# Attention couples with the guard's product in a score bank, early output products, and normalisations without products on zeros

### Which function is being tuned?

```python
x = x + proj(softmax(q k^T * scale + mask) v)      # per head, after a normalisation of x
# L1_xattn: 16 heads of 64, queries from 512 tokens, keys and values from 512 tokens + 77 context tokens
# L2_xattn:  8 heads of 64, the same with rotated context keys
# L3_attn:  16 heads of 64, causal; a core makes the output of its own 256 tokens only
```

### What was edited?

1. keep_warm in the normalisations gets counts of 0 (unused names go).
2. The guard's product goes to bank 1, the odd score bank. It waits for the maxima alone, no longer for the inverts. The first score of an odd head waits for the copies of the guard before it.
3. The context's maxima are written to columns 400 on of the score bank in PSUM instead of to SBUF, and the score bank is released after the minimum.
4. Output products of the couples but the last two and of tiles 0 to 2 ("early": 18 in L1_xattn, 6 in L2_xattn, 12 in L3_attn) are issued among the steps of the last iteration, in banks 0, 1 and 7; tile 3 uses bank 3. The rest follow as before.
5. The pairs of couple 1 use banks 7, 6, 5, and each waits only for its own kind of couple 0. The last v product goes to bank 4 and behind guard 0. The divide step stands behind the guard, which on VectorE is the place it had.

```diff
-WARM_NORM, WARM_NORM_AGAIN, WARM_FEATURES, WARM_SCORE, WARM_END, WARM_OUT = 8, 8, 2, 2, 8, 3
-WARM_ROPE, WARM_OPERANDS = 8, 4
+WARM_NORM, WARM_NORM_AGAIN, WARM_FEATURES = 0, 0, 0
...
+        self.early = [(c, i) for c in range(last - 1) for i in range(min(self.tiles, 3))]
...
-        steps += values + early + [("guard", 0)]
+        steps += values[:-1] + early + [("guard", 0)] + values[-1:]
...
-                slots[places[-1] + 1 if I > 2 else 3].append(("divide", g - 1))
+            if g == last:
+                for n, (c, i) in enumerate(self.early):
+                    slots[1 + n * (2 * I - 1) // len(self.early)].append(("early", c, i))
...
+            if g:
+                steps.append(("divide", g - 1))
             steps.append(("value", g, I - 1))
...
-        return self.sub.core.ps[:, (7, 6, 5)[self.kinds.index(kind)] if g == 0 else 7, :]
+        return self.sub.core.ps[:, (7, 6, 5)[self.kinds.index(kind)] if g <= 1 else 7, :]
...
-        if g:
+        if g == 1:
+            e.wait_ge(s["low"], 2 * self.pair_job(kind, 0) + 2)
+        elif g:
             e.wait_ge(s["low"], 2 * self.pair_job(kind, g))
...
-        return self.sub.core.ps[:, 2 + n % 3, :]
+        return self.sub.core.ps[:, 4 if n == len(self.halves) - 1 else 2 + n % 3, :]
...
+        if t == self.score_tiles[0] and h % 2 and h > 1:
+            e.wait_ge(s["guarded"], h - 1)
...
-            out = co.max_ctx[:, n % 2, :]
-            e.tensor_reduce(out, bank[:, 0:self.tiles * 80].rearrange("p (i k) -> p i k", k=80)[:, :, 0:NC], AX.X,
-                            ALU.max, negate=True).then_inc(s["maximum"], 1)
-            e.wait_ge(s["maximum"], n + 1)
-            e.tensor_tensor(g, g.bitcast(F32), out, ALU.min).then_inc(s["guard_ready"], 1)
+            out = bank[:, 400:400 + self.tiles]
+            link(e.tensor_reduce(out, bank[:, 0:self.tiles * 80].rearrange("p (i k) -> p i k", k=80)[:, :, 0:NC], AX.X,
+                                 ALU.max, negate=True))
+            e.tensor_tensor(g, g.bitcast(F32), out, ALU.min).then_inc(s["maximum"], 1)
...
-        if self.ctx:
-            e.wait_ge(s["guard_ready"], 2 * g + 2)
-        else:
-            e.wait_ge(s["maximum"], self.score_count(g))
-        if g >= 2:
-            e.wait_ge(s["inverted"], self.tiles * (g - 1))
-        elif g == 1:
-            e.wait_ge(s["guarded"], 2)
+        e.wait_ge(s["maximum"], self.score_count(g))
         for i in range(self.tiles):
-            last = e.matmul(co.ps[:, 6, i * 128:i * 128 + 128], co.guard_narrow[:, g % 2, i, :], co.quad("identity_r"),
+            last = e.matmul(co.ps[:, 1, i * 128:i * 128 + 128], co.guard_narrow[:, g % 2, i, :], co.quad("identity_r"),
                             start=True, stop=True, skip_group_check=True)
...
+    def early_tensor(self, e, g, i):
+
+        s, last = self.sub.s, self.couples - 1
+        if (g, i) == self.early[0]:
+            e.wait_ge(s["weighed"], last - 1)
+        if (g, i) == (0, 1):
+            e.wait_ge(s["guarded"], self.heads)
+        self.out_product(e, g, i)
```

More of the change, by code:

```diff
@@ L410 @@
             "ka_scalar", "ka_moved", "ka_pool", "keep_loaded", "keep_turned", "keep_ready"],
-    wide=["ctx_ready", "ones_filled", "pair_projected", "ctx_rotated", "values_made", "values_kept", "guard_ready", "sums_made",
+    wide=["ctx_ready", "ones_filled", "pair_projected", "ctx_rotated", "values_made", "values_kept", "sums_made",
           "inverted", "weighed", "step_p", "picked", "own_ready", "own_features"],
@@ L2264, in guard_scalar @@
             row = 64 + 32 * part
-            e.activation(co.q_low[64:65, self.q_cols(2 * g + part)], co.ps[row:row + 1, 6, 0:self.nq], ACT.Copy)\
+            e.activation(co.q_low[64:65, self.q_cols(2 * g + part)], co.ps[row:row + 1, 1, 0:self.nq], ACT.Copy)\
                 .then_inc(s["guarded"], 1)
@@ L2273, in expo_tensor @@
         else:
[L2274 removed]
+            e.wait_ge(s["values_kept"], len(self.halves) - 1)
         if i == 0:
@@ L2337, in value_tensor @@
         e.wait_ge(s["probs"], 2 * n + 2)
+        if n == 0:
+            e.wait_ge(s["values_kept"], len(self.halves))
         if i == 0 and g >= 2:
@@ L2403, in tensor @@
                 self.sum_tensor(e, step[1])
+            elif kind == "early":
+                self.early_tensor(e, step[1], step[2])
     def scalar(self, e):
@@ L2446, in gpsimd, with out_bank, out_product @@
                 added += self.expo_gpsimd(e, step[1], step[2], step[3])
+    def out_bank(self, i):
+        return self.sub.core.ps[:, (0, 1, 7, 3)[i], 0:128]
+    def out_product(self, e, g, i):
+        co, w, last = self.sub.core, self.sub.w, self.couples - 1
+        return e.matmul(self.out_bank(i), co.o[:, g * N + i * 128:g * N + i * 128 + 128], w("wo")[:, g * 128:g * 128 + 128],
+                        start=g == 0, stop=g == last and "bo" not in self.sub.at, skip_group_check=True)
+    def early_tensor(self, e, g, i):
[5 more added lines that the diff above has]
+        self.out_product(e, g, i)
     def output_tensor(self, e):
@@ L2453, in output_tensor @@
         e.wait_ge(s["weighed"], last)
-        for g in range(last + 1):
+        for g in range(last):
             for i in range(self.tiles):
-                if g == last:
-                    e.wait_ge(s["weighed"], last + i + 1)
-                ins = e.matmul(co.ps[:, i, 0:128], co.o[:, g * N + i * 128:g * N + i * 128 + 128],
-                               w("wo")[:, g * 128:g * 128 + 128], start=g == 0, stop=g == last and "bo" not in self.sub.at,
-                               skip_group_check=True)
-                if g == last:
-                    if "bo" in self.sub.at:
-                        ins = e.matmul(co.ps[:, i, 0:128], co.c("ones")[:, 0:128], w("bo"), start=False, stop=True,
-                                       skip_group_check=True)
-                    ins.then_inc(s["out"], 1)
+                if (g, i) not in self.early:
+                    self.out_product(e, g, i)
+        for i in range(self.tiles):
+            e.wait_ge(s["weighed"], last + i + 1)
+            ins = self.out_product(e, last, i)
+            if "bo" in self.sub.at:
+                ins = e.matmul(self.out_bank(i), co.c("ones")[:, 0:128], w("bo"), start=False, stop=True,
+                               skip_group_check=True)
+            ins.then_inc(s["out"], 1)
     def output_vector(self, e, link, into):
@@ L2471, in output_vector @@
             e.wait_ge(s["out"], i + 1)
-            link(e.tensor_tensor(into[:, i, :], into[:, i, :], co.ps[:, i, 0:128], ALU.add))
+            link(e.tensor_tensor(into[:, i, :], into[:, i, :], self.out_bank(i), ALU.add))
 def wide_sublayer(core, load_next, clear, key, number, norm, wide, **kinds):
```

7 lines of the change are left out of this document (3 added, 4 removed).

### What did one profiled run look like?

How to read it: one execution, slowest core, us unless ns; L and a number is a source line. 1 busy time by engine, 2 the same in 40 slices (tenths; PEclk the granted TensorE clock), 3 DMA queues, 4 the chain that set the end, 5 groups by cost and what they waited for, 6 DMA issues and landing times. The chain is left out here.

```text
span 913.3 us, 11184 instructions; the slowest of 8 cores (903.4 to 913.3 us)
## 1 busy us (share of the span) xinstructions
PE 783.3 (86%) x3924; PEld 457.5 (50%) x3939; DVE 480.6 (53%) x1056; ACT 387.3 (42%) x709; POOL 240.4 (26%) x334
## 2 busy tenths in 40 slices
PE   1999788889987898899987989878898888789888
PEld 0665435655423444444454546534445465567467
DVE  2545463676716676767545334466654554442443
ACT  1345442453665554444423654444441442321342
POOL 1120000022103385555610000125551253331100
PEclk9799977988999998988999999998999985766789
DMA  5000210020000000000011001000002100002300
GB/s 142 1 1 1 96 36 0 8 86 1 1 1 26 1 0 1 1 0 1 1 41 41 1 13 50 10 1 0 1 1 95 35 1 1 1 1 79 118 1 6
DMA packets 3345, 20.60 MB, mean 23 GB/s; under 512 B 653, under 2 KB 1114, under 8 KB 2522
## 3 DMA queue, kind: packets, MB, share of 16 engines
q1 hardware_dynamic: 3290, 19.89, 6.6%
HBM read 19.75 MB, written 0.13 MB: 22 GB/s over the span
## 5 line engine op out<-in xcount | busy, mean ns | idle before, releaser
L2302 ACT ACTIVATE v<-ps 128x512 f32<-128x512 f32 (+2 forms) x152 | 83.2, 562 | 98.6 <-PE ps L2285 63.2
L2241 DVE TENSOR_REDUCE guard_narrow<-ps 128x1 fp32r<-128x512 f32 (+1 forms) x128 | 80.7, 651 | 84.2 <-PE ps L2216 46.8
L1451 ACT ACTIVATE v<-ps 128x512 f32<-128x512 f32 (+2 forms) x137 | 87.8, 678 | 61.7 <-PE ps L1392 59.5
L2284 PE MATMUL ps<-q_high,k_both 128*128 128x512 f32 (+4 forms) x184 | 91.7, 499 | 3.9 <-issue 2.2
L2330 POOL TENSOR_TENSOR p<-p,v 128x512 f32<-128x512 f32 (+1 forms) x68 | 84.8, 1273 | 6.2 <-ACT v L2302 4.6
L2344 PE MATMUL ps<-v 128*64 128x512 f32 (+5 forms) x368 | 83.4, 556 | 0.1
L1480 DVE TENSOR_REDUCE guard_narrow<-ps 128x2 fp32r<-128x1024 f32 (+4 forms) x68 | 63.4, 970 | 30.4 <-PE ps L1355 29.9
L1392 PE MATMUL ps<-q_units,k_pads 128*128 128x512 f32 (+4 forms) x256 | 74.4, 386 | 2.7 <-ACT v L1451 2.3
L2373 DVE RECIPROCAL sums<-ps 128x128 f32<-128x128 f32 x64 | 59.0, 938 | 30.0 <-PE ps L2360 19.9
L2285 PE MATMUL ps<-q_low,k_high 65*128 65x512 f32 (+4 forms) x184 | 74.3, 404 | 0.0
L522 PE MATMUL ps<-idle,identity_b 128*128 128x512 bf16 x207 | 61.9, 440 | 14.4 <-PEq L1923 4.6
(11 more groups left out here) (381 smaller groups left out, 1396.2 us busy)
## 6 DMA issues: line engine op xcount, KB each, us to landing
v<-in_L_ffn_gate_up SPq DMA_DIRECT2D x1, 2816.0 KB, 16.3
weights_odd<-in_L_ffn SPq DMA_DIRECT2D x1, 2135.0 KB, 9.8
weights_odd<-in_L_attn SPq DMA_DIRECT2D x1, 2113.0 KB, 8.2
weights_odd<-in_L_xattn SPq DMA_DIRECT2D x1, 2050.0 KB, 10.1
weights_odd<-in_L_ffn SPq DMA_DIRECT2D x1, 1540.0 KB, 8.1
weights_odd<-in_L_xattn SPq DMA_DIRECT2D x1, 1359.0 KB, 7.7
weights_odd<-in_L_attn_g SPq DMA_DIRECT2D x1, 912.5 KB, 5.1
weights_even<-in_L_attn_l SPq DMA_DIRECT2D x1, 896.5 KB, 5.2
```

Of the source, the lines that this page charges most:

```text
L1451: e.activation(out, src, ACT.Exp, scale=self.scale).then_inc(s["probs"], 1)
L2241: e.tensor_reduce(g[:, t:t + 1], bank[:, 0:m], AX.X, ALU.max, negate=True).then_inc(s["maximum"], 1)
L2284: e.matmul(bank, co.k_both[:, k], co.q_high[:, qc:qc + m], start=True, stop=False, skip_group_check=True)
L2302: e.activation(self.probs(n)[0:keys, 0:m], co.ps[0:keys, 2 + n % 2, 0:m], ACT.Exp, scale=self.scale)\
```

### How long did it take before?

| | |
|---|---|
| times of 3 runs | 912.62, 915.52, 937.79 us, median 915.52 |
| the profiled execution | 915.16 us, of which the span of its slowest core 913.3 us |
| spans of the eight cores | 903.4 to 913.3 us |
| mean granted TensorE clock by core | 0.890 to 0.902 of full speed |

### Did it help?

Faster: a run takes 4.4% less time than it did.

| | before | after |
|---|---|---|
| median of the runs | 914.07 us (4 runs) | 873.21 us (4 runs: 872.16, 872.53, 873.89, 916.34) |
| ratio after to before, 95% interval | | 0.9558 (0.952 to 0.9597) |
| profiled execution, span of its slowest core | 915.16, 913.3 us | 872.16, 870.4 us |
| spans of the cores | 903.4 to 913.3 us | 862.6 to 870.4 us |
| granted clock by core | 0.890 to 0.902 | 0.888 to 0.897 |

The 916.34, in which one die ran at a lower clock than the other, and a 937.79 among the four of before stand in the medians and not in the ratio. A second timing of the same kernel later (six runs) gave 873.46 us and 0.9532 (0.9481 to 0.9583).

A forecast was written before the change was run, and what follows sets the result against it. TensorE was taken as the bound nearly everywhere, held by waits at the guard product and low clock after them. Terms 17.7 - 2.4 + 3.0 + 34 - 18 = 34.3 us off 915.16 gave 881; range 860 to 910, own forecast 865 to 898.

The forecast's parts named there:

- L1_xattn, waits and clock: Couples of L1_xattn: shorter guard waits and full clock save 17.7 us (bounds 9 and 19).
- early products, L1_xattn: Last couple of L1_xattn grows by 4.2 us, the tail gives back 1.8: net 2.4 us lost.
- L2_xattn, early products in it: L2_xattn: 2.6 us of waits and 1.8 of clock saved, 1.4 lost to early products: 3.0 saved.
- L3_attn: L3_attn: guard waits of 2.95 us go and the clock stays full; 34 us saved.
- other starts: Starts of the wide attentions (couple 1's own pair banks, late v product): taken as 0 us.
- normalisations: 13 normalisations without products on zeros: 8 us saved, 26 lost to low clock; net 18 lost (bounds -12 and +31).
- The waits: Guard product: no wait in L3_attn, about 0.4 us left in L1_xattn, minimum at 0.2 us beside GpSimd.
- Rival C: L1_xattn: the minimum still waits for GpSimd and couples stay as they were; 899 us, chance 0.08.
- Rival A: L3_attn stays at half clock, its couples having small products; 915 us, with part of the clock 900; chance 0.19.
- Rival B: Normalisations: pauses without products on zeros cost nothing; 855 us, chance 0.13.
- rival D: Clock stays low after the normalisations, 13 sublayers lose 5 us each instead of 2; 920 us, chance 0.08.

The follow-up runs named there:

- experiment 5: Changed kernel with the 8, 8 and 2 products on zeros put back in the normalisations; 863.87 us, ratio 0.9399.
- experiment 4: Kernel before the change with only the normalisations' products on zeros taken out; 938.7 us, ratio 1.021.
- exp. 6: Changed kernel without early output products, all standing behind the sum again; 870.24 us, ratio 0.9525.
- exp. 7: Changed kernel with the wide attentions' starts as before (couple 1's pairs in bank 7, last v product ahead of guard 0); 880.37 us, ratio 0.9613.
- experiment 1: Changed kernel with the context's maxima written to SBUF again, so the minimum reads SBUF; 901.4 us, ratio 0.9791.
- experiment 3: Kernel before the change with 12 products on zeros ahead of the wait for the inverts, in L3_attn alone; 890.97 us, ratio 0.9736.
- experiment 10: Changed kernel with products on zeros back in all normalisations but L3_xattn and L3_ffn, early output products in L3_attn only; 861.06 us, ratio 0.9336.

### Why was the prediction right, and where its terms were off?

The forecast was 881.0, the time is 873.2, inside the narrow range of 865 to 898. The sum gave 34.3 us; the medians by sublayer give 42.5. In experiment 5, without the normalisations' edit, the three wide sublayers gain 18.3, 4.1 and 37.4, together 59.7. The edit's price is what is missing from it in the 42.5: 15.6 in the other sublayers and 1.6 in these three, 17.2. The direct comparisons agree once the cores at 0.81 are left out: 18.1 by experiment 5, 17.9 by experiment 4.

| term | forecast | measured |
|---|---|---|
| L1_xattn, waits and clock | 17.7 | 18.4 from guard 0 to guard 7 (139.7 to 121.3) |
| early products, L1_xattn | -2.4 | -1.9 (exp. 6) |
| L2_xattn, early products in it | +3.0 | +4.1 |
| L3_attn | +34 | +37.4 (35.7 with the normalisation's edit) |
| other starts | 0 | +2.5 (exp. 7); 0.2 and 1.0 of it are in the two rows above |
| normalisations | -18 | -17.2 by sublayers; -18.1 (exp. 5) and -17.9 (exp. 4) on the cores that never stood at 0.81; by times -14.5 and -19 |

- **The waits** went as predicted: none in L3_attn, 0.32 us in L1_xattn against 0.4, the minimum 0.16 against 0.2. Rival C is refuted by that duration, and experiment 1 shows that the operand's place is the cause. By the rule of the Trainium skill ("SBUF — State Buffer", "Who interferes with whom") that a VectorE instruction with at most one SBUF input does not contend with GpSimd, the runs agree in both directions: 0.16 us with one such input, 1.08 and 1.21 with two.
- **L1_xattn:** couples of 17.8 us at clock 1.00 (forecast 17.9), the last couple 18.96 (19), the tail 6.13 (6.2). The whole sublayer, with its starts and early products, gained 18.3 without the normalisations' edit, where 15.3 were forecast. The parts shown are the waits and clock (0.7 more), the starts (1.3) and the early products (0.5 less cost); 0.5 is not traced.
- **L2_xattn** was undersized by 1.1: guard 0 to guard 3 became 5.5 us shorter, where I took 4.4. The first guard's wait stayed, as said (1.7 us).
- **L3_attn:** couples of 8.64 us, forecast 8.75, all at full clock. From guard 0 to guard 7 it saved 33.2 (91.6 to 58.4) against 31.4, because the two couples ahead of guard 2 gained 4.0 where I counted the one wait of 2.95, and the rest 0.7 more; the last couple took 9.12 (forecast 8.4). I took 34 out of a sum that I gave as 35, though its terms (31.4, 2.7 for the last couple, 1.5 at the tail) make 35.6, and the starts added 1.0. Rival A is refuted by experiment 3: low clock was two thirds of the price, and it hung on the waits.
- **The other starts** at 0 were a miss within their bounds. I had both ends, a saving of 2.3 in each of L1_xattn and L2_xattn and a loss of 1.0, and no row that told them apart; it is a saving of 2.5 over three sublayers.
- **The normalisations:** the net of -18 came out at -17.2. The saved part, on the profiled cores: the way to a sublayer's first turn became shorter by 2.6 us in L0_xattn, 2.0 in L2_ffn, 1.5 in L3_xattn and in L3_ffn, 0.8 in L0_attn and in L0_ffn, 0.3 in L3_attn, and longer by 0.1 in the six others, 9.0 together where 8 were forecast. L3_xattn's 1.5 was forecast as 2.5. The cost is then some 26, as forecast. But 2 in each sublayer is wrong, and that the sum of 13 such terms came out is luck: net of what was saved, 4.3 in L2_attn_g, 3.5 in L2_attn_l, 2.8 in L1_ffn, and 0.3 in L1_xattn. The clock itself did what was forecast: in the 2 us from the first turn on, the profiled core showed 0.50 to 0.56 in ten of the twelve sublayers looked at (all but L3_ffn). What it cost is another matter: in L1_xattn it was 0.50 for 6 us from the turn on, and only 0.3 us were lost. By the rule of the Trainium skill ("TensorE: Matmul & The Clock Gate", "Why this matters for your kernels") on pauses between bursts the trace agrees in L2_attn_g: 6.23 us of standing still, then 12.10 us for 7.82 us of products. It does not in L0_attn, where 3.22 us of waiting ahead of the turns were followed by a clock of 1.00 for the next 13 us. Rival B (pauses cost nothing) is refuted by experiments 4 and 5; rival D needed 5 us in each of 13, and in the changed kernel no sublayer lost that in the median. In experiment 4 the four cores at 0.81 lost 8 and 9 us in L2_attn_g and L2_attn_l, the other four 4.5 and 3.6. So losses above 5 us exist, but in two sublayers, and only where the clock of 0.81 came on top.

So the total was off by 8, the sum of misses of one sign: 3.0 in L1_xattn, 1.1 in L2_xattn, 3.4 in L3_attn and 0.8 in the normalisations. The terms that fell short were the ones I had cut below what the rows gave (in L3_attn 34 of 35 and one wait for two couples) and the starts, set to 0 for want of a row.

### What carries over to other kernels?

A short wait of TensorE, where it bounds the kernel, had two prices here, its length and the low clock behind it. In L3_attn the second was about twice the first (23.5 us, and 12.2 that hold some small parts of the starts too), and it can be measured apart by filling the wait with products whose results nobody reads. The same holds the other way round: such products were worth having where TensorE would stand still ahead of dense work, and experiment 4 shows what taking them out cost (2.1%, some of it by cores at 0.81), so an edit that bundles a gain with this should be timed in parts. Where the slowest of many cores sets the time, compare lengths by stage and core: in the changed kernel the wide attentions differ by at most 0.3 us between the cores, where the times resolve four. Look at the single cores before a median is trusted, since a median over two groups of cores is a length that no core took, and at the clock of each group.

### What was not expected of the hardware?

- Cores that run the same instructions on data of the same size take one of a few lengths in a sublayer. L2_attn_g takes 56.1, 57.7, 63.0 or 64.3 us with the products on zeros, and 58.1, 62.0, 64.9 or 65.9 without them; the 63.04 of experiment 5 goes with clock 0.81 over the whole sublayer, the 56.11 with 1.00.
- The 63.0, 64.3 and 65.9 belong to a granted clock that stood still at 0.81, neither 0.50 nor 1.00. It was seen from L1_ffn or L2_attn_g to the start of L2_xattn, on four cores of experiment 5, four of experiment 4 and two of experiment 10, always on the neighbours 0 and 1, 2 and 3, 4 and 5, or 6 and 7 together, while other cores of the same die were at 1.00. The profiled executions of the other kernels have no such stretch of 8 us or more. What brings it on was not found.
